# Two context half-blocks of a fused GNN and attention kernel merged into one, two products moved by a slot

**Profile.** How to read it: one execution, slowest core, us unless ns; L and a number is a source line. 1 busy time by engine, 2 the same in 40 slices (tenths; PEclk the granted TensorE clock), 3 DMA queues, 4 the chain that set the end, 5 groups by cost and what they waited for, 6 DMA issues and landing times.

```text
span 636.4 us, 21409 instructions
## 1 busy us (share of the span) xinstructions
PE 614.0 (96%) x5578; PEld 561.4 (88%) x5578; DVE 560.0 (88%) x2147; ACT 543.5 (85%) x1604; POOL 458.5 (72%) x1000
## 2 busy tenths in 40 slices
PE   8878999999999999999999999999999999999985
PEld 7778999999999999999999999999999999999764
DVE  5788999999999999999999999999999999998753
ACT  3248989889998988999898899989889998988985
POOL 2237887877787787778778777877877787786663
PEclk9998999999999999999999999999999999999989
DMA  5275556556565655666565456656556565655420
GB/s 183 66 191 148 155 148 182 145 138 153 165 166 148 179 143 137 150 164 166 148 173 148 137 151 162 167 149 178 144 138 150 161 167 150 181 138 143 124 55 35
DMA packets 50853, 94.30 MB, mean 148 GB/s; under 512 B 9217, under 2 KB 9218, under 8 KB 50818
## 3 DMA queue, kind: packets, MB, share of 16 engines
q1 hardware_dynamic: 50818, 93.89, 55.3%
HBM read 26.74 MB, written 8.39 MB: 55 GB/s over the span
## 4 chain that ended last, share of the span: by engine, by line
PE 88%; DVE 3%; ACT 3%; issue 3%; POOL 1%; DMA 1%; SPq 1%; POOLq 0%; DVEq 0%; ACTq 0%
PE ps_front L304 47%; PE ps_t L313 17%; PE ps_s L331 10%; PE ps_ctx L352 9%; PE ps_front L313 4%; ACT probs L484 1%; DMA bk_sb<-bk 1%; POOL attn L770 1%; ACT attn_t L494 0%; SPq L226 0%; DVE masked L604 0%; DVE kq L730 0%; DVE l_sum L636 0%; DVE w_lo L689 0%; DVE stats L581 0%
## 5 line engine op out<-in xcount | busy, mean ns | idle before, releaser
L770 POOL TENSOR_SCALAR attn<-probs,inv_sum 128x256 f32<-128x256 f32 x512 | 255.6, 512 | 111.8 <-issue 41.7
L484 ACT ACTIVATE probs<-masked,neg_max 128x256 f32<-128x256 f32 x512 | 256.7, 507 | 53.2 <-POOL neg_max L760 52.8
L604 DVE CUSTOM_DVE_ANT_0 masked<-ps_s,mask 128x256 f32<-128x256 f32 x512 | 193.9, 416 | 25.4 <-PE ps_s L331 16.6
L313 PE MATMUL ps_t<-ident,attn 128*128 128x128 f32 x1024 | 156.5, 275 | 7.1 <-ACT attn_t L494 4.8
L494 ACT ACTIVATE attn_t<-ps_t 128x512 f32<-128x512 f32 x256 | 151.1, 591 | 1.1 <-PE ps_t L313 1.1
L313 PEld LDWEIGHTS ps_t<-ident,attn 128*128 128x128 f32 x1024 | 117.0, 140 | 22.0 <-issue 14.3
L331 PE MATMUL ps_s<-kq_stack 96*128 96x256 f32 x512 | 119.3, 315 | 0.0
L484 ACT ACTIVATION_READ_ACCUMULATOR probs<-masked,neg_max 128x1 f32 x512 | 99.8, 195 | 0.0
L331 PEld LDWEIGHTS ps_s<-kq_stack 96*128 96x128 f32 x512 | 78.0, 191 | 12.8 <-DVE row_max L604 12.3
L304 PE MATMUL ps_front<-w_hi,h1t_hi 128*128 128x256 f32 x256 | 75.1, 294 | 2.6 <-DVE h1t_lo L665 2.6
L304 PE MATMUL ps_front<-h2t_hi,w_hi 128*128 128x256 f32 x256 | 71.9, 281 | 0.4 <-DVE h2t_lo L695 0.4
(11 more groups left out here) (77 smaller groups left out, 1529.3 us busy)
## 6 DMA issues: line engine op xcount, KB each, us to landing
kq_stack<-kq SPq DMA_DIRECT2D x384, 128.0 KB, 2.6
x_sb<-x SPq DMA_DIRECT2D x32, 256.0 KB, 2.8
adjt_sb<-adjt SPq DMA_DIRECT2D x32, 256.0 KB, 4.4
adjq_sb<-adjq SPq DMA_DIRECT2D x32, 256.0 KB, 2.8
mask<-adjq_sb SPq DMA_DIRECT2D x32, 256.0 KB, 2.3
out<-out_sb SPq DMA_DIRECT2D x32, 256.0 KB, 2.8
w_raw<-w SPq DMA_DIRECT2D x1, 512.0 KB, 3.8
w_raw<-wo SPq DMA_DIRECT2D x1, 256.0 KB
```

Of the source, the lines that this page charges most:

```text
L313: last = nc.tensor.transpose(dst[:, f, t * P:t * P + P], src[:, t, f * P:f * P + P], ident[:, :])
L484: last = nc.scalar.activation(probs[p][:, t, :], masked[p][:, t, :], ACT.Exp, bias=neg_max[:, p, t:t + 1], scale=SCALE2, accum_out=row_sum ...
L604: last = v.tensor_tensor_reduce(out=masked[p][:, t, :], in0=ps_s[p][:, t, :], in1=mask[m][:, t, :], scale=1.0, scalar=LOWEST, op0=ALU.mult ...
L770: last = gp.tensor_scalar(attn[p][:, t, :], probs[p][:, t, :], inv_sum[:, p, t:t + 1], 0.0, ALU.mult, ALU.add)
```

**Timings so far.**

| | before |
|---|---|
| median of 3 runs | 636.91 us (636.82 to 637.83) |
| the profiled execution's own time | 638.27 us |
| its span in the profile | 636.4 us |
| mean granted TensorE clock | 0.995 of full speed |
| TensorE busy | 614.0 us, 96% |
| VectorE busy | 560.0 us, 88% |
| ScalarE busy | 543.5 us, 85% |
| GpSimd busy | 458.5 us, 72% |
| chain that ended last, share of TensorE | 88% |

**Task.**

```python
h = relu(layernorm(x))
agg = (adj @ h) / max(adj.sum(-1, keepdims=True), 1e-6)
x = x + relu(concat([h, agg], -1) @ W.T)          # self product + neighbour product
h = relu(layernorm(x))
q, k, v = (h @ Wq.T + bq), (h @ Wk.T + bk), (h @ Wv.T + bv)   # 8 heads of 32
attn = softmax((q @ k.T) * 32**-0.5 * (adj + adj))
x = x + (attn @ v) @ Wo.T + bo                    # attn @ v is the "context"
```

**Change tried.** The two context halves become one block of 32 matmuls, behind the scores of head 6 (slot 5) and before that slot's transposes. The self product moves from slot 5 to the end of slot 6, the v product from slot 1 to the end of slot 2. The copies and the low part that read their results move with them on ScalarE and VectorE. The transposed attention of heads 0 to 3 gets two buffers, taken by the batch's parity; that of heads 4 to 7 keeps one.

```diff
--- before.py
+++ after.py
@@ -136,7 +136,8 @@
         row_sum, inv_sum = sb("row_sum", [P, 2, T]), sb("inv_sum", [P, 2, T])
         probs = [sb(f"probs{p}", [P, T, N]) for p in range(2)]
         attn = [sb(f"attn{p}", [P, T, N]) for p in range(2)]
-        attn_t = sb("attn_t", [P, H, T, N])
+        attn_t_first = [sb(f"attn_t_first{p}", [P, G, T, N]) for p in range(2)]
+        attn_t_last = sb("attn_t_last", [P, G, T, N])
         ctxt = (sb("ctxt_hi", [P, T, N], F32R), sb("ctxt_lo", [P, T, N], F32R))
         out_sb = [sb(f"out_sb{p}", [P, T, F]) for p in range(2)]
 
@@ -168,7 +169,7 @@
         s_attn_t = sem("s_attn_t")
         s_attn_copied = sem("s_attn_copied")
 
-        s_ctx_half, s_ctx = sem("s_ctx_half"), sem("s_ctx")
+        s_ctx = sem("s_ctx")
         s_ctx_hi, s_ctx_lo = sem("s_ctx_hi"), sem("s_ctx_lo")
         s_out, s_added = sem("s_out"), sem("s_added")
         s_stats1, s_mv1, s_var1 = sem("s_stats1"), sem("s_mv1"), sem("s_var1")
@@ -344,13 +345,14 @@
                 for n in range(count):
                     mm(ps_t[1][:, n % T, :P], ident[:, :], ident[:, :], start=True, stop=True)
 
-            def context(i, ft):
-
-                for c in range(T):
-                    for j in range(G):
-                        h = G * ft + j
-                        last = mm(ps_ctx[D * j:D * j + D, ft, :], v_sb[i[1] % 2][:, c, D * h:D * h + D],
-                                  attn_t[:, h, c, :], start=(c == 0), stop=(c == T - 1))
+            def context(i):
+
+                for ft, attn_t in enumerate((attn_t_first[i[1] % 2], attn_t_last)):
+                    for c in range(T):
+                        for j in range(G):
+                            h = G * ft + j
+                            last = mm(ps_ctx[D * j:D * j + D, ft, :], v_sb[i[1] % 2][:, c, D * h:D * h + D],
+                                      attn_t[:, j, c, :], start=(c == 0), stop=(c == T - 1))
                 return last
 
             def output_bias():
@@ -390,21 +392,15 @@
                             warm(WARM_PRODUCT)
                         if at_start(m, 1):
                             warm(WARM_SECOND)
-                    if g == 4 and there(i, -1):
+                    if g == 5 and there(i, -1):
                         m = shifted(i, -1)
 
                         wait_count(pe, s_attn_copied, m, H, H)
-                        context(m, 1).then_inc(s_ctx, 1)
-                    if g == 5 and there(i, 3):
-                        m = shifted(i, 3)
-
-                        if at_start(m, 0):
-                            pe.wait_ge(s_w_lo, 1)
-                        wait_count(pe, s_h1t_lo, m, 1, 1)
-                        bank_read(pe, (s_v_copied, shifted(m, -2)),
-                                      (s_added, shifted(m, -5)),
-                                      (s_self_copied, shifted(m, -1)))
-                        product(ps_front[0], h1t, W, first_m=W0).then_inc(s_self, 1)
+                        wait_count(pe, s_v_copied, m, 1, 1)
+                        wait_count(pe, s_ctx_lo, m, 1, 0)
+                        if at_start(m, 0):
+                            pe.wait_ge(s_bias_copied, 1)
+                        context(m).then_inc(s_ctx, 1)
                     if g == 7 and there(i, 2):
                         m = shifted(i, 2)
 
@@ -430,7 +426,7 @@
                         wait_count(pe, s_at_lo, m, 1, 1)
                         bank_read(pe, (s_q_lo, shifted(m, -1)), (s_nbr_in_lo, m), (s_l0_sum, shifted(m, -1)))
                         product(ps_front[1], at, nbr_in).then_inc(s_nbr, 1)
-                    if g == 1 and there(i, 1):
+                    if g == 2 and there(i, 1):
                         m = shifted(i, 1)
 
                         wait_count(pe, s_h2t_lo, m, 1, 1)
@@ -438,15 +434,6 @@
                                       (s_self_copied, shifted(m, 1)),
                                       (s_v_copied, shifted(m, -1)))
                         product(ps_front[0], h2t, W, first_m=WV).then_inc(s_v, 1)
-                    if g == 2 and there(i, -1):
-                        m = shifted(i, -1)
-
-                        wait_count(pe, s_attn_copied, m, H, G)
-                        wait_count(pe, s_v_copied, m, 1, 1)
-                        wait_count(pe, s_ctx_lo, m, 1, 0)
-                        if at_start(m, 0):
-                            pe.wait_ge(s_bias_copied, 1)
-                        context(m, 0).then_inc(s_ctx_half, 1)
                     if g == 4 and there(i, 3):
                         m = shifted(i, 3)
 
@@ -466,6 +453,16 @@
                                       (s_k_lo, shifted(m, -1)),
                                       (s_h2t_lo, shifted(m, -1)))
                         transposed(ps_front[2], y2).then_inc(s_y2t, 1)
+                    if g == 6 and there(i, 3):
+                        m = shifted(i, 3)
+
+                        if at_start(m, 0):
+                            pe.wait_ge(s_w_lo, 1)
+                        wait_count(pe, s_h1t_lo, m, 1, 1)
+                        bank_read(pe, (s_v_copied, shifted(m, -2)),
+                                      (s_added, shifted(m, -5)),
+                                      (s_self_copied, shifted(m, -1)))
+                        product(ps_front[0], h1t, W, first_m=W0).then_inc(s_self, 1)
             run(pe, iteration)
 
         @block.scalar
@@ -490,34 +487,25 @@
 
                 wait_count(act, s_attn_t, i, H, g + 1)
                 used = shifted(i, g // H)
-                wait_count(act, s_ctx if g % H >= G else s_ctx_half, used, 1, 0)
-                nc.scalar.activation(attn_t[:, g % H, :, :], ps_t[g % 2][:, :, :], copy)\
+                if g % H < G:
+                    wait_count(act, s_ctx, used, 1, -1)
+                    held = attn_t_first[used[1] % 2]
+                else:
+                    wait_count(act, s_ctx, used, 1, 0)
+                    held = attn_t_last
+                nc.scalar.activation(held[:, g % G, :, :], ps_t[g % 2][:, :, :], copy)\
                   .then_inc(s_attn_copied, 1)
 
             def iteration(i):
                 for g in range(H):
                     if head_there(i, g - 4):
                         attn_copy(i, g - 4)
-                    if g == 4 and there(i, -1):
+                    if g == 6 and there(i, -1):
                         m = shifted(i, -1)
 
                         wait_count(act, s_ctx, m, 1, 1)
                         wait_count(act, s_out, m, 1, 0)
                         nc.scalar.activation(ctxt[0][:, :, :], ps_ctx[:, :, :], copy).then_inc(s_ctx_hi, 1)
-                    if g == 4 and there(i, 1):
-                        m = shifted(i, 1)
-
-                        wait_count(act, s_v, m, 1, 1)
-                        wait_count(act, s_ctx, m, 1, -1)
-                        nc.scalar.activation(v_sb[m[1] % 2][:, :, :], ps_front[0][:, :, :], copy)\
-                          .then_inc(s_v_copied, 1)
-                    if g == 6 and there(i, 3):
-                        m = shifted(i, 3)
-
-                        wait_count(act, s_self, m, 1, 1)
-                        wait_count(act, s_l0_sum, m, 1, 0)
-                        nc.scalar.activation(self_part[:, :, :], ps_front[0][:, :, :], copy)\
-                          .then_inc(s_self_copied, 1)
                     if g == 7 and there(i, 2):
                         m = shifted(i, 2)
 
@@ -553,6 +541,20 @@
                         wait_count(act, s_v, m, 1, 0)
                         nc.scalar.activation(h2t[0][:, :, :], ps_front[2][:, :, :], ACT.Relu)\
                           .then_inc(s_h2t_hi, 1)
+                    if g == 5 and there(i, 1):
+                        m = shifted(i, 1)
+
+                        wait_count(act, s_v, m, 1, 1)
+                        wait_count(act, s_ctx, m, 1, -1)
+                        nc.scalar.activation(v_sb[m[1] % 2][:, :, :], ps_front[0][:, :, :], copy)\
+                          .then_inc(s_v_copied, 1)
+                    if g == 6 and there(i, 3):
+                        m = shifted(i, 3)
+
+                        wait_count(act, s_self, m, 1, 1)
+                        wait_count(act, s_l0_sum, m, 1, 0)
+                        nc.scalar.activation(self_part[:, :, :], ps_front[0][:, :, :], copy)\
+                          .then_inc(s_self_copied, 1)
                     if g == 6 and there(i, 2):
                         m = shifted(i, 2)
 
@@ -694,12 +696,6 @@
                         wait_count(dve, s_h2t_hi, m, 1, 1)
                         v.scalar_tensor_tensor(h2t[1][:, :, :], ps_front[2][:, :, :], 0.0, f32(h2t[0][:, :, :]),
                                                ALU.max, ALU.subtract).then_inc(s_h2t_lo, 1)
-                    if g == 5 and there(i, -1):
-                        m = shifted(i, -1)
-
-                        wait_count(dve, s_ctx_hi, m, 1, 1)
```

(8 more changed lines are left out.)

**Outcome.** The kernel now needs 7.7% more time.

The changed kernel takes 686.35 us (median of 4 runs, 684.67 to 686.99) against 636.87 us before: the ratio is 1.0765, with a 95% interval from 1.0746 to 1.0784. The profiled execution took 684.67 us, its span is 682.8 us (before: 636.4 us), at a mean granted TensorE clock of 0.995 as before. First the busy times on the page of the changed kernel, then its chain of work that ended last.

The account below looks back on a forecast made before the run. The prediction took TensorE, 96% busy, to bound the kernel. Waits of 0.75 us plus 0.1 for the semaphore minus 0.1 saved gave 0.75 us a batch, +22 us on 636.9: 659, stated as 658 us (642 to 672).

Parts of the forecast that it names:

- The contexts leave the place ahead of the neighbour product and of y2's transposes, and y2 can't follow: TensorE, both contexts, 1.07 us each: it reaches those points near 327.55 and 329.06 us, while y2 ends at 329.81 us.
- The first wait is for VectorE's h1t_lo, 0.5 us, the second for y2, 0.25 us more: TensorE waits about 0.5 us at the neighbour product, then 0.25 us more at y2's transposes, 0.75 us a batch.
- 0.1 for the semaphore: Term added to TensorE's two waits for passing the semaphore, 0.1 us a batch.
- the 0.39 us that VectorE had idled: VectorE's wait on the scores of head 3, forecast as regained: h1t_lo ends at 328.04 us, y2 at 329.81 us.
- Copies that move with their products come near their readers and may cost a few tenths: Copies and lo parts moved on ScalarE and VectorE lie close to their readers; a few tenths more may be lost.
- One block saves about 0.1 us a batch: One context block on TensorE saves an entry, where weight loads idled 0.17 us each; about 0.1 us a batch counted.
- About 29 batches count: The 0.75 us a batch was taken over about 29 batches with all stages present, +22 us.

**Why the prediction had the direction right and the size wrong.**

The prediction was 658 us (642 to 672), slower with a chance of 0.83; measured were 686.35 us, a loss of 49.5 us where about 21 were forecast.

The main cause: TensorE carries out its queue in program order, and the change took the context's work (2.3 us a batch) out from ahead of two points where TensorE needs the results of slower chains on other engines, and moved the self product to a place where its PSUM bank isn't free yet. TensorE waits 0.63 us a batch before the transposes of attention head 1, 0.51 us before those of y2 and 0.49 us before the self product, 1.63 us in all; one block instead of two gives 0.3 us back, and the period grows from 18.38 to 19.78 us, 43.6 us over 31 periods. Matmul work isn't added. What the runs showed of each part:

- *The contexts leave the place ahead of the neighbour product and of y2's transposes, and y2 can't follow.* Right. Counted from the scores of head 1, y2 ended at 10.7 us; 10.6 were forecast, 11.0 were measured before. With the first half of the context put back to slot 2, in the kernel whose v copy comes early, both waits were gone and the time fell from 672.09 to 655.56 us. That is less than the two waits are worth, since 0.38 us a batch of new waits came in their place and the 0.3 us of the single block was lost.
- *The first wait is for VectorE's h1t_lo, 0.5 us, the second for y2, 0.25 us more.* The place was right; the makers and the sizes weren't. TensorE stopped one operation sooner, at the transposes of head 1 (start 350.17 us). They waited for GpSimd's attention of head 1 (ended 350.04) and for ScalarE's copy of head 7 out of their PSUM buffer (ended 350.02); h1t_lo, done 0.25 us ahead of the product, was no longer the last. The pair of waits cost 1.14 us, not 0.75 or, with 0.1 for the semaphore, 0.85. That 0.1 had no row behind it; in the changed kernel the transposes start 0.13 us behind the attention and 0.05 us behind y2. The contexts had been counted at 2.14 us, their matmul records; with entries and exits they took 2.34. And y2 was taken to gain the 0.39 us that VectorE had idled, with no term for GpSimd, whose rstd held it: it gained 0.23. With at_hi (0.62 us) out of GpSimd's way and the v copy early, the wait before y2's transposes fell to 0.04 us and the kernel took 662.31 us, 9.8 us less than with the early v copy alone; the wait before the transposes of head 1 stayed, for ScalarE's copy.
- *Copies that move with their products come near their readers and may cost a few tenths.* This is the step that failed: it was named and left out of the sum. The v copy had gone behind the exponentials of head 5, and the self product, which writes the same bank, waited 0.49 us for it. With that one copy put ahead of the exponentials the kernel took 672.09 us, 14.3 us less.
- *One block saves about 0.1 us a batch.* It saved 0.3: 32 matmuls ran in 1.86 us, two halves in 2.0, and the delays at entry went from 0.18 + 0.09 us to 0.09. The Trainium skill, TensorEngine Tiling (Array Packing), section Key Properties, says that a change of tiling mode drains the engine. By that one block saves a drain, and the smaller sum agrees, though no run here times a drain by itself.
- *About 29 batches count.* 31 periods did, and fill and drain took 2.8 us more.

The sum with the measured terms: 1.14 + 0.49 - 0.3 = 1.33 us, times 31 is 41 us; 1.40 us by the period. Of the 28 us that were missing, the wait on the v copy is 15 us (0.49 x 31) and the undersized first two are 9 us (0.29 x 31); the larger saving takes 6 us off. The rest is the two more periods, fill and drain, 0.07 us a period that the sum leaves open, and 3 us by which the medians lie further apart than the two profiled executions.

No single move is the cause by itself, and the moves don't add up. One block in slot 4 with all else as before took 649.35 us, since it waits for a copy that only its second half needs. The later products and copies, with both context halves ahead of slot 4's products again and the v copy early, took 663.1 us: in the trace the self product no longer stands in slot 5, and TensorE waits in slot 6 for ScalarE's copies, 0.56 us before the transposes of head 3 and 0.14 us before the self product. With the second half of the context there it is 655.56 us, so in slot 5 the context is a help. What of the change is good (the shorter block, 0.3 us a batch) is small against any hole that it leaves.

The Trainium skill, PSUM — Partial Sum Buffer, section Engine vs sequencer instructions, has ScalarE, VectorE and GpSimd as strict FIFO and matmuls in program order. By that rule a move on one engine delays all that stands behind it, and the trace agrees: with at_hi alone moved behind rstd, GpSimd's rstd started 0.4 us sooner and its negated maximum behind at_lo 0.5 us later, both counted from the scores of head 1, and the kernel went from 686.35 to 700.72 us. The Trainium skill, Perfetto Trace Analysis, section Optimization Strategy, says that a gap that repeats on the engine that should be saturated can mean that buffers are too few. Here that fits the self product on ps_front[0] (0.49 us a batch), and in part the transposes of head 1, whose buffer and data came free within 0.02 us of each other; the wait before y2's transposes ended with data.

Open: how the whole block in slot 5 does with the products and copies at their old places, and how the moved products do with the v copy late and both context halves back, neither of which was run; the 5.3 us of fill and drain of the kernel with the first half back; and whether another bank for the self product would free it.

**What to carry to other kernels.**

On an in-order engine that is nearly full, list for each point where it needs another engine the time at which the maker is done, counted from a common start, and the time at which the engine arrives; the slack is the difference, and a move of work from ahead of the point to behind it spends it at once (here 1.0 us of slack at y2's transposes, 2.3 us moved). Do this for all engines that feed the point, and again for each copy that moves, its buffer's next writer above all. When two makers end together, as the attention and ScalarE's copy did here, speeding one of them up gives nothing. A wait that is "perhaps a few tenths" belongs in the sum as soon as it recurs in every batch.

**What the runs showed of the hardware that was not expected.**

- 32 context matmuls in a row, each with 32 columns of weights, took 1.86 us from the first start to that of the next operation, 58 ns each; in two blocks of 16 they took 63 ns each (1.0 us a block).
- TensorE's busy time rose from 614.0 to 620.8 us with the same 5578 matmuls: a matmul's record outlasts the start of the next, and where gaps open less of it overlaps. The idle time by the bracket, 0.47 + 0.42 + 0.23 = 1.12 us a batch, is for the same reason less than the 1.63 us by which the starts moved apart.
- GpSimd's power for rstd on 128 x 2 numbers took 0.71 us, more than its copy of 128 x 512 to at_hi, 0.62 us.
